# Layer-norm tiles before the expert steps, SiLU handed over bank by bank, a bf16 broadcast and repeated waits left out, in an 8-core recurrent-plus-experts kernel

**Profiler page.** One profiled execution on the slowest core, in us unless ns is written; L12 is line 12 of the kernel. 1 busy time (PEld: TensorE's weight loads), 2 busy tenths in 40 slices (PEclk: granted clock), 3 DMA queues, 4 the chain that ended last, 5 costly groups with the idle time before them and its releaser, 6 DMA issues.

```text
span 1937.9 us, 19821 instructions; the slowest of 8 cores (1925.4 to 1937.9 us)
## 1 busy us (share of the span) xinstructions
PE 1608.1 (83%) x7084; PEld 684.4 (35%) x7084; DVE 818.4 (42%) x1652; ACT 185.6 (10%) x355; POOL 251.2 (13%) x351
## 2 busy tenths in 40 slices
PE   0136436499999999999999999999999999999996
PEld 0002102144444444444444444444444444444432
DVE  0263455534444443444443443444443444444432
ACT  0001001001000101000100100100100100100111
POOL 1000000021112111111111111211111111111012
PEclk9967668699999999999999999999999999999998
DMA  9910110131222231221212122222223121212067
GB/s 153 170 54 0 44 44 1 44 131 44 87 58 86 75 87 55 76 87 44 87 44 87 44 87 77 81 61 87 69 62 87 44 87 44 87 46 85 1 76 98
DMA packets 58846, 134.87 MB, mean 70 GB/s; under 512 B 3761, under 2 KB 7986, under 8 KB 57730
## 3 DMA queue, kind: packets, MB, share of 16 engines
q1 hardware_dynamic: 48354, 120.66, 21.6%
q0 software_dynamic: 10400, 12.95, 5.4%
HBM read 129.76 MB, written 16.78 MB: 76 GB/s over the span
## 4 chain that ended last, share of the span: by engine, by line
PE 66%; DVE 15%; ACT 5%; issue 5%; another core or an unknown queue 4%; DMA 3%; DVEq 2%; ACTq 0%; POOLq 0%; SPq 0%
PE pb L57 66%; DVE acc L57 6%; DVE t_sb L57 4%; ACT silu_sb L57 4%; DMA out<-inter_sb 3%; DVEq L65 1%; DVE x L57 1%; ACT L57 1%; DVE xnT L57 1%; DVE inter_sb L57 1%; DVE xb L57 0%; DMA xt_buf<-xt 0%; DVE rA L57 0%; DVE sg L57 0%
## 5 line engine op out<-in xcount | busy, mean ns | idle before, releaser
L57 PE MATMUL pb<-xnT,warena 128*128 128x512 bf16 x4608 | 1028.7, 381 | 42.9 <-issue 21.1
L57 PEld LDWEIGHTS pb<-xnT,warena 128*128 128x128 bf16 x4608 | 439.9, 98 | 603.7 <-issue 103.0
L57 DVE TENSOR_TENSOR t_sb<-silu_sb,pb 128x512 bf16<-128x512 bf16 x272 | 174.8, 684 | 875.4 <-ACT silu_sb L57 875.4
L57 PE MATMUL pb<-inter_sb,warena 128*128 128x512 bf16 x2176 | 491.7, 379 | 0.9 <-DVE acc L57 0.9
L57 POOL CAST warena<-xt_buf 128x512 bf16<-128x512 f32 (+1 forms) x320 | 223.7, 745 | 1557.1 <-PE pb L57 1010.0
L57 DVE TENSOR_TENSOR acc<-acc,pb 128x512 f32<-128x512 f32 x576 | 356.5, 681 | 3.8 <-PE pb L57 3.3
L57 PEld LDWEIGHTS pb<-inter_sb,warena 128*128 128x128 bf16 x2176 | 212.6, 98 | 258.5 <-issue 3.2
L57 ACT ACTIVATE silu_sb<-pb 128x512 bf16<-128x512 f32 x272 | 147.6, 595 | 1337.0 <-PE pb L57 1337.0
L57 DVE TENSOR_TENSOR inter_sb<-t_sb,m_sb 128x512 bf16<-128x512 bf16 x256 | 113.1, 503 | 5.9
L57 PE MATMUL pb<-xb,onesc 128*1 128x512 bf16 (+1 forms) x40 | 20.6, 515 | 98.5 <-DVE x L57 98.5
L57 PE MATMUL pb<-m_em,selm 16*128 16x512 bf16 x64 | 23.8, 371 | 39.8 <-DVE acc L57 39.8
(11 more groups left out here) (67 smaller groups left out, 244.3 us busy)
## 6 DMA issues: line engine op xcount, KB each, us to landing
xt_buf<-ewu SPq DMA_DIRECT2D x16, 2048.0 KB
xt_buf<-ewd SPq DMA_DIRECT2D x16, 2048.0 KB
xt_buf<-ewg SPq DMA_DIRECT2D x15, 2048.0 KB
out<-xt SPq DMA_DIRECT2D x1, 8192.0 KB
xt_buf<-xt SPq DMA_DIRECT2D x8, 1024.0 KB, 9.4
out<-inter_sb POOLq DMA_DIRECT2D x16, 512.0 KB, 8.3
xt_buf<-dmat SPq DMA_DIRECT2D x2, 2048.0 KB
xt_buf<-xt SPq DMA_DIRECT2D x2, 512.0 KB, 68.6
```

The lines of the kernel that those rows point to most:

```text
L57: return Inst(getattr(self.real, name)(*a, **kw))
```

**Starting point.**

| | us |
|---|---|
| median of 3 runs | 1938.96 (1935.13 to 1940.16) |
| the profiled execution's own time | 1939.47 |
| its span (core 7, the slowest; cores 1925.4 to 1937.9) | 1937.9 |

**Reference program.**

```python
xn = layernorm(x)                                 # x: (2, 8192, 1024), fp32
# recurrent layer, 64 states
u  = einsum('btd,ds->bts', xn, B)
h_t = sigmoid(A_diag) * h_{t-1} + u_t             # scan over t
s  = einsum('bts,sd->btd', hs, C) + xn @ D
# feed-forward layer: one shared expert and 16 routed ones, I = 512, top 2
r = sigmoid(xn @ gate_w + gate_b)
v, i = top_k(r, 2);  v = v / sum(v)
mlp(x, wg, wu, wd) = (silu(x @ wg) * (x @ wu)) @ wd
f = xn + mlp(xn, shared) + sum_k v_k * mlp(xn, expert i_k)
out = x + s * silu(f)
```

**Modification.** Four things change. A wait on a semaphore for a value that the same engine has already waited for, or for a lower one, is left out. The broadcast of the mean and of the inverse deviation takes bf16 operands, which DVE copies from the fp32 rows, and one more small load brings a bf16 row of ones. In a half step the gate and up products of each column block raise the semaphore by themselves, ACT's SiLU and DVE's product each wait for their own block. All five tiles are emitted before step 0.

```diff
--- before.py
+++ after.py
@@ -50,6 +50,7 @@
 
     def __init__(self, real):
         self.real = real
+        self.hwm = {}
 
     def op(self, name, *a, **kw):
         if self.real is None:
@@ -57,6 +58,10 @@
         return Inst(getattr(self.real, name)(*a, **kw))
 
     def wait(self, sem, val):
+        key = id(sem.h)
+        if self.hwm.get(key, -1) >= val:
+            return
+        self.hwm[key] = val
         if self.real is not None:
             self.real.wait_ge(sem.h, val)
 
@@ -106,6 +111,9 @@
         rB = sb("rB", [1, TB], F32)
         rC = sb("rC", [1, TB], F32)
         rD = sb("rD", [1, TB], F32)
+        rDb = rD[:, :].bitcast(BF16)
+        rCb = rDb[0:1, 0:TB]
+        rAb = rDb[0:1, TB:2 * TB]
         x2 = sb("x2", [128, 4 * TB], BF16)
         xb = sb("xb", [128, 2 * TB], BF16)
         rtb4 = sb("rtb4", [128, 64], F32)
@@ -139,6 +147,7 @@
         onesc = sb("onesc", [128, 1], BF16)
         onescf = sb("onescf", [128, 1], F32)
         onesr = sb("onesr", [1, 128], F32)
+        onesrb = sb("onesrb", [1, 128], BF16)
 
         pb = [ps(f"pb{i}", [128, 512]) for i in range(8)]
 
@@ -198,6 +207,7 @@
 
             G.op("dma_start", out=selm[:, :], in_=selm_in).inc(sgc, 16)
             G.op("dma_start", out=onesc[:, :], in_=ones_in).inc(sgc, 16)
+            G.op("dma_start", out=onesrb[:, :], in_=onesr_in).inc(sgc, 16)
             G.op("dma_start", out=a_sb[:, :], in_=adiag[:, None]).inc(sgc, 16)
             G.op("dma_start", out=gb_sb[:, :], in_=gb[:, None]).inc(sgc, 16)
             G.op("dma_start", out=bsb[:, :].rearrange("p (c s) -> p c s", c=8),
@@ -205,7 +215,7 @@
             G.op("dma_start", out=csb[:, :], in_=cmat).inc(sgc, 16)
             G.op("dma_start", out=gsb[:, :].rearrange("p (c e) -> p c e", c=8),
                  in_=gw.rearrange("(c p) e -> p c e", p=128)).inc(sgc, 16)
-            n_gc = 7
+            n_gc = 8
 
             RETIRE = {}
 
@@ -352,12 +362,15 @@
                 SC.drain()
                 k = SC.op("activation", rA[:, 0:W], rB[:, 0:W], AF.Exp,
                           scale=-0.5).inc(ssc, 1)
-                T.wait(ssc, k)
+                V.wait(ssc, k)
+                V.op("tensor_copy", rCb[:, 0:W], rC[:, 0:W])
+                k = V.op("tensor_copy", rAb[:, 0:W], rA[:, 0:W]).inc(sv, 1)
+                T.wait(sv, k)
                 t_wait_bank(4)
                 t_wait_bank(5)
-                T.op("matmul", pb[4][:, 0:W], onesr[:, :], rC[:, 0:W],
+                T.op("matmul", pb[4][:, 0:W], onesrb[:, :], rCb[:, 0:W],
                      start=True, stop=True)
-                k = T.op("matmul", pb[5][:, 0:W], onesr[:, :], rA[:, 0:W],
+                k = T.op("matmul", pb[5][:, 0:W], onesrb[:, :], rAb[:, 0:W],
                          start=True, stop=True).inc(spe, 1)
 
                 V.wait(spe, k)
@@ -576,6 +589,7 @@
                         T.wait(sv, XNT_RDY[tb + 1])
                     for bank in (0, 1, 2, 3):
                         t_wait_bank(bank)
+                    FILLS = []
                     for ic in (2 * ih, 2 * ih + 1):
                         bank = ic % 2
                         for c in range(8):
@@ -588,21 +602,24 @@
                                       wslot((3 * e + 1) % 5, c, ic, "gu"),
                                       xnT_c(c, off, TB),
                                       start=(c == 0), stop=(c == 7))
-                    FILL = kk.inc(spe, 1)
+                        FILLS.append(kk.inc(spe, 1))
+                    FILL = FILLS[-1]
                     if tb == 3 and ih == 1:
                         RETIRE[3 * e] = FILL
                         RETIRE[3 * e + 1] = FILL
-                    SC.wait(spe, FILL)
                     if k > 0:
                         SC.wait(sv, prev_inter[k - 1])
-                    for ic in (2 * ih, 2 * ih + 1):
+                    SILUS = []
+                    for ii, ic in enumerate((2 * ih, 2 * ih + 1)):
+                        SC.wait(spe, FILLS[ii])
                         kk = SC.op("activation",
                                    silu_sb[:, ic * TB:(ic + 1) * TB],
                                    pb[ic % 2][:, :], AF.Silu)
-                    SILU = kk.inc(ssc, 1)
+                        SILUS.append(kk.inc(ssc, 1))
+                    SILU = SILUS[-1]
                     lastsc[0] = lastsc[1] = SILU
-                    V.wait(ssc, SILU)
-                    for ic in (2 * ih, 2 * ih + 1):
+                    for ii, ic in enumerate((2 * ih, 2 * ih + 1)):
+                        V.wait(ssc, SILUS[ii])
                         kk = V.op("tensor_tensor",
                                   t1_sb[:, ic * TB:(ic + 1) * TB],
                                   silu_sb[:, ic * TB:(ic + 1) * TB],
@@ -630,15 +647,9 @@
                         if 4 <= m < 3 * (E + 1):
                             wstage(m, RETIRE.get(m - 5))
 
-            emit_tile(0)
-            emit_tile(1)
-            emit_step(0)
-            emit_tile(2)
-            emit_step(1)
-            emit_tile(3)
-            emit_step(2)
-            emit_tile(4)
-            for k in range(3, len(steps)):
+            for it in range(5):
+                emit_tile(it)
+            for k in range(len(steps)):
                 emit_step(k)
             down_group(len(steps) - 2, 0)
             down_group(len(steps) - 2, 1)
```

**Effect.** Change in run time: -5.6%.

The changed kernel takes 1825.76 us against 1937.51 us before, medians of runs on the same chip; the ratio is 0.9435 with a 95% interval of 0.9406 to 0.9464, so about 110 us are gained. The profiled execution took 1824.27 us with a span of 1822.7 us on core 0. The median lies 2 us under the predicted range; the ratio, applied to the 1938.96 us of the table ahead, gives 1829 us, just inside it. In some executions, before the change as after it, the cores of one die or of both show a lower granted clock and take some per cent longer (one of the ten of the changed kernel: 0.878 to 0.893 on one die, 1977.53 us); the medians count these, the ratios and the profiles leave them out.

The account below looks back on a forecast made before the run. The prediction took PE to set the pace in the long stretch of expert steps, its matmuls alone wanting about 21.2 of 22.36 us a step. Sum: 1939 - 70 (steps) - 22 (tile phase) = 1847 us, range 1828 to 1882.

Parts of the forecast that it names:

- The steps: 70 us predicted: Long stretch of expert steps: earlier additions and fewer repeated waits remove most of PE's 71 us waiting, plus a little hidden.
- the profile's 71 us of PE waiting: PE's waits between 400 and 1850 us, 49.9 and 21.1 us over some 65 steps; most expected to go.
- a little that the view hides: Expert steps: a small gain beyond the listed waits, unsized by itself, included in the 70 us.
- The tile phase: 22 us predicted: Tiles and first steps: 11 us from packing, 1.5 us less in each of five tiles from the broadcast, 3 from ACT's table.
- Emitted together, steps 0 and 1 (64 matmuls) should take about 18 us each: Tile phase: steps 0 and 1 at about 18 us and step 2 about 23, against 24, 24 and 26.
- the 44 matmuls at 220.70: Profile before the change, tile phase: matmuls ending tile 2's stretch from 174.13, 8 of them read as still the tile's.
- The broadcast: 1.5 us a tile predicted: Tile phase: the 3.76 us broadcast falls to about 1 us as two bf16 matmuls, copies counted, in each of five tiles.
- The two copies: Tile phase: the copies on DVE for the bf16 broadcast add about 1.3 us a tile.
- ACT's table: 3 us predicted: Tile phase: ACT changes its function table less often, a gain put at 3 us.
- The other side: Clock sinks from 1.00 to 0.92 once PE has no pauses: step 22.8 us, time about 1947 us; slower given 0.03.
- The extra load of a row of ones: Start of the kernel: one more load costs about 1 us.

**Why the prediction was right in its direction and cause, and what it mis-sized.**

**The cause of the gain.** The kernel fell from 1937.5 to 1825.8 us. 79.0 of the about 110 us come from the long stretch of expert steps (63 steps, read from the first routing broadcast, the matmul that opens a step with the routing weights, to the last), where PE used to lose over 1 us at each step's border and now runs through: a step went from 22.40 to 21.14 us, the median over the cores. Two parts of the change do this, about equally, at two different gaps. SiLU and DVE's product, started on the first column block while PE fills the second, bring DVE's additions ahead of the routing broadcast; with that part alone undone PE waits 0.46 us for the additions at a step's border, and the 63 steps lose 33.3 us. Leaving out waits for values that were already seen removes a gap ahead of the gate products; with that part alone undone the gap is 0.51 us in the step read from the trace, and the 63 steps lose 32.9 us. With both undone they lose 74.6 us. That is 8.4 us more than the sum, and most of it is one more repeated wait of PE: between the end of the additions and the routing broadcast PE then takes 0.24 us and not 0.14, which is 6.3 us in 63 steps. It costs time only where PE waits for the additions. The other 2 us stay open; the repeated waits of ACT and DVE don't show there, as the way from the start of the second down products, where the half's matmuls end, to the additions is 2.65 us with them and without.

**The steps: 70 us predicted, 79.0 measured.** The prediction put it that the profile's 71 us of PE waiting (49.9 for DVE's additions, 21.1 for issue) would go, "and a little that the view hides". The mechanism was right and the hidden part too small. The view of waits counts a matmul as busy to its modelled end, 0.37 us behind the start, while matmuls of 512 columns follow each other every 0.22 us; the first part of each gap is so counted as busy. In the timelines before and after, the way from the second down products to the routing broadcast fell from 4.23 to 3.55 us and from there to the gate products from 0.85 to 0.31, together 1.22 us, where the view lists idle times of 0.62 and 0.48 us. The 0.12 us that it hides are 7.6 us in 63 steps; some 2 of the 79.0 us are not accounted for in this way. From routing broadcast to routing broadcast a step is read without that error.

**The 4.4 us that the two edits don't explain.** With both parts undone a step still takes 22.327 us and not 22.396. The change also turned round two waits of ACT: that for the previous step's scaling now stands ahead of that for PE, and one wait fewer lies between the half's end and SiLU. From the start of the down product to SiLU the timelines have 0.31 us before and 0.26 us in the kernel with both parts undone, which is about that size. The new order of the tiles is not the cause, as alone it leaves the step at 22.409 us. The order of the two waits was not tried by itself.

**The tile phase: 22 us predicted, 29.7 measured, with the wrong division.** The tile phase runs from the first matmul to the first routing broadcast and holds the five tiles and the steps 0 to 3. The prediction gave 14 us to the new order of tiles and steps (11 for steps 0 to 2 packed together, 3 for ACT table changes) and 7.5 to the bf16 broadcast. The runs, each with one part put back, give 3.3 us to the order, 10.9 to the broadcast, 9.1 to the SiLU hand-over and 6.8 to the left-out waits; the sum is 30.1. The step that failed is "Emitted together, steps 0 and 1 (64 matmuls) should take about 18 us each". They do, 17.4 us for step 0, but not because they are emitted together. The tiles-first edit alone in the kernel before gives 0.9991 of its time, and step 0 there still needs 7.1 and 9.8 us for its halves with 4.5 us of standstill between them; with the old order put back into the changed kernel the standstill is 1.74 us and the second half takes 7.07 us, between tiles. With the whole-half SiLU alone put back the two are 4.11 and 9.58 us, with the repeated waits alone put back 2.16 and 7.07. What slowed steps 0 and 1 was the pause between their halves, in which ACT and DVE worked off a whole half (in step 0 with a table load of 1.28 us ahead of it), and TensorE's half speed behind that pause: after 4.53 us without a matmul the next ones follow each other every 0.43 us at a granted clock of 0.50, which is 1.2 GHz, after 1.74 us every 0.22 us at 1.00, 2.4 GHz. The hand-over shortens the pause, so both costs go. The Trainium skill, page "TensorE: Matmul & The Clock Gate", section "Part 1: The HAM clock gate", says that the slow clock is the resting state and that activity releases it; the traces agree. One reading of the prediction was off without consequence: of the 44 matmuls at 220.70, 12 are the tile's, not 8.

**The broadcast: 1.5 us a tile predicted, about 2.2 measured** (10.9 us over five tiles, the first of them half as wide). The two copies were priced at 1.3 us; the trace has 0.76 us for both, because they overlap by 0.07 us and take 0.41 each. The price of the matmuls, about 1 us against 3.76, was met with 1.01. The Trainium skill, page "FP8 and Floating Point Precision", section "TensorE Precision Notes", counts four passes for a true fp32 matmul; 3.76 to 1.01 is 3.7 times.

**ACT's table: 3 us predicted, about 3.8 by the trace.** With the old order put back, three table loads of 1.28 us stand in the chain, ahead of the logarithm of tiles 2 to 4; with the tiles in a row they are gone, since the trace has no load between a tile's logarithm and exponential or from one tile to the next. That is about all that the order is worth (3.3 us), so what else it does nets to about nothing. Before, the loads ahead of SiLU stood in the chain too; in the kernel with the old order, where SiLU waits for its own block only, they don't.

**The clock.** The other side was a granted clock that sinks once PE has no pauses. In the profiled execution of the changed kernel it stayed at 1.00 from 320 to 1740 us on the slowest core, with PE busy 398 of each 400 us from 400 to 1600. The Trainium skill, page "TensorE: Matmul & The Clock Gate", section "Part 1: The HAM clock gate", says that a die falls to 13/16 of the clock once three of its cores run dense matmuls; with all eight cores at it, the executions compared here don't show it.

**The start.** The extra load of a row of ones was priced at 1 us, which the prediction's sum leaves out; the first matmul starts at 76.3 us against 76.4, with 11 us between the cores of one execution, so no cost shows.

**What to carry to other kernels.**

Where one engine sets the pace, look at the border between iterations for what ends its idle time, and then at how late the consumer chain starts: handing over a column block as soon as it is full costs two more semaphore increments and two more waits a half and took 33 us out of the 63 steps and 9 us out of the tile phase here. Waits are instructions; seven of them ahead of one matmul, all satisfied by then, cost PE half a microsecond a step, and a table of the values already waited for removes them at build time. A reordering that packs work doesn't cure the pauses inside the work: it was worth 3.0 us of the tile phase alone, and 3.3 us in company with the other parts. Try it alone before giving it the gain.

**What the runs showed of the hardware.**

- In these runs satisfied waits cost PE time where it had little work in its queue. With the repeated waits put back and nothing else, they leave 0.51 us ahead of the gate products, which stand behind one routing matmul; ahead of the down products, behind 32 matmuls, the chain of the same kernel shows no such gap.
- The gains of the two main edits add to less than their joint effect, 66.2 against 74.6 us. A satisfied wait of PE between DVE's additions and the routing broadcast is hidden while the additions are done early; where PE waits for them it is not: PE's wait is 0.46 us without the repeated waits and 0.56 us with them in the two kernels that wait for whole halves.
